# Coordinate bands, one distance product and a reordered group tail in a fused attention and graph-network kernel

**Trace summary.** How to read it: one execution, slowest core, us unless ns; L and a number is a source line. 1 busy time by engine, 2 the same in 40 slices (tenths; PEclk the granted TensorE clock), 3 DMA queues, 4 the chain that set the end, 5 groups by cost and what they waited for, 6 DMA issues and landing times. The chain is left out here.

```text
span 622.7 us, 14938 instructions
## 1 busy us (share of the span) xinstructions
PE 566.6 (91%) x4922; PEld 505.7 (81%) x4922; DVE 459.2 (74%) x968; ACT 478.1 (77%) x1550; POOL 469.1 (75%) x338
## 2 busy tenths in 40 slices
PE   3564899999999999999999999999999999999995
PEld 2453888889898888888898888888898888888884
DVE  3683588787887878787887878787887878776444
ACT  2374696969787896969797897969697887959541
POOL 6948186978979696978979696978879696963150
PEclk9869699999999999999999999999999999999998
DMA  6919181826446281926345281917355371900000
GB/s 202 228 59 192 61 179 35 204 63 172 91 132 121 93 177 34 207 63 173 81 143 111 102 168 34 213 58 179 75 151 102 113 140 35 220 20 12 8 20 17
DMA packets 51532, 69.85 MB, mean 112 GB/s; under 512 B 4537, under 2 KB 38992, under 8 KB 47280
## 3 DMA queue, kind: packets, MB, share of 16 engines
q1 hardware_dynamic: 51504, 69.50, 46.1%
HBM read 48.32 MB, written 20.97 MB: 111 GB/s over the span
## 5 line engine op out<-in xcount | busy, mean ns | idle before, releaser
L539 ACT ACTIVATE prob<-prob,minus_max 128x128 f32<-128x128 f32 x512 | 198.2, 397 | 10.9 <-DVE minus_max L779 10.9
L418 POOL TENSOR_TENSOR prob<-prob,neg 128x1024 f32<-128x1024 f32 x64 | 157.9, 2467 | 5.0
L414 POOL TENSOR_TENSOR prob<-adj_t,we 128x1024 f32<-128x1024 f32 x64 | 124.0, 1938 | 14.1 <-PE ps_t L1096 9.4
L539 ACT ACTIVATION_READ_ACCUMULATOR prob<-prob,minus_max 128x1 f32 x512 | 100.2, 196 | 0.0
L779 DVE TENSOR_REDUCE minus_max<-prob 128x8 f32<-128x1024 f32 x64 | 77.7, 1215 | 1.2
L1096 PE MATMUL ps_t<-ident,prob 128*128 128x128 f32 x512 | 69.0, 278 | 2.0 <-ACT probT L550 2.0
L550 ACT ACTIVATE probT<-ps_t 128x512 f32<-128x512 f32 x128 | 69.0, 595 | 0.0
L737 DVE TENSOR_TENSOR prob<-ps_s,prob 128x1024 f32<-128x1024 f32 x48 | 57.8, 1203 | 14.1 <-PE ps_s L1007 14.0
L1096 PEld LDWEIGHTS ps_t<-ident,prob 128*128 128x128 f32 x512 | 57.6, 142 | 8.9 <-issue 3.4
L477 POOL TENSOR_TENSOR late<-ghn,late 128x512 f32<-128x512 f32 x15 | 24.3, 1619 | 39.2 <-issue 36.6
L1108 PE MATMUL ps_s<-probT,v_pad 128*32 128x128 f32 x1024 | 39.2, 278 | 14.9 <-ACT probT L550 14.9
(11 more groups left out here) (217 smaller groups left out, 1731.3 us busy)
## 6 DMA issues: line engine op xcount, KB each, us to landing
Q<-qk_dram SPq DMA_DIRECT2D x64, 256.0 KB, 4.4
qk_dram<-q_split SPq DMA_DIRECT2D x16, 512.0 KB, 2.8
qk_dram<-k_split SPq DMA_DIRECT2D x16, 512.0 KB, 3.5
K<-qk_dram SPq DMA_DIRECT2D x32, 256.0 KB, 7.5
K<-qk_dram SPq DMA_DIRECT2D x64, 128.0 KB, 8.0
xt<-in_x_dram SPq DMA_DIRECT2D x16, 256.0 KB, 4.1
adj_t<-in_adj_dram SPq DMA_DIRECT2D x16, 256.0 KB, 2.7
xr<-in_x_dram SPq DMA_DIRECT2D x16, 256.0 KB, 2.8
```

Source lines behind the costliest of these rows:

```text
L414: gp.tensor_tensor(prob[:, b], adj_t[:, parity, b].unsqueeze(1).broadcast_to([P, H, P]), we[:, :].unsqueeze(2).broadcast_to([P, H, P]), AL ...
L418: gp.tensor_tensor(prob[:, b], prob[:, b], neg[:, b].unsqueeze(1).broadcast_to([P, H, P]), ALU.add).then_inc(edge_made, 1)
L539: last = nc.scalar.activation(prob[:, b, h], prob[:, b, h], ACT.Exp, bias=minus_max[:, b, h:h + 1], accum_out=sums[:, b, h:h + 1])
```

**Timings so far.**

- median of 3 runs: 627.23 us (626.77 to 627.74)
- profiled execution: 624.51 us, span 622.7 us
- mean granted TensorE clock: 0.973
- TensorE (PE) busy: 566.6 us, 91%
- ScalarE (ACT) busy: 478.1 us, 77%
- GpSimd (POOL) busy: 469.1 us, 75%
- VectorE (DVE) busy: 459.2 us, 74%
- DMA: 69.85 MB, mean 112 GB/s

**Task.**

```python
# 64 matrices x[b] of 128 rows by 128 features, adj[b] of 128 by 128
h = relu(layernorm(x))
x = x + attention(h, edge=adj, mask=adj) @ W_o.T      # 8 heads of 16, softmax over masked scores
h = relu(layernorm(x))
# graph block on h, mask = adj
c = relu(bn2(conv17(relu(bn1(conv1(hT))))) + hT)      # 17 taps along the rows
s = h @ w_se.T + b_se                                 # 3 coordinates for each row
dist = sum(s*s)[:, :, None] + sum(s*s)[:, None, :] - 2 * s @ s.T
A = exp(-dist) * adj
n = A @ relu(h @ w_msg.T + b_msg)
gi, gh = concat(c, n) @ w_ih.T + b_ih, h @ w_hh.T + b_hh
r, z = sigmoid(gi_r + gh_r), sigmoid(gi_z + gh_z)
x = x + (1 - z) * tanh(gi_n + r * gh_n) + z * h
```

**Patch.** Each group's 3 coordinates were one three-part product over 512 columns, from which ScalarE made U (coordinates and squares) in 3-row strips, and two DMAs moved strips to V. Now four fp32 matmuls with 32 output rows each put 24 rows of coordinates of each matrix into one of four partition bands of a 128-column tile, ahead of the odd taps; a ScalarE activation and nine VectorE operations make U and a block-structured V, and one fp32r product of 512 columns stands behind the third flip. VectorE takes the odd and even taps' sums straight from PSUM, two operations each. The distance exponential writes back to PSUM and stands behind the third probT copy. The neighbour sum (nmp) moves behind the last pair tap, ghn ahead of the first weighing, weigh 2 and 3 ahead of the next group's scores; the gates take the high parts of n and c first and their low parts last. Orders on VectorE, ScalarE and GpSimd follow. The setup computes the row selectors once (`pick_rows`, a dozen small VectorE operations), and loads the coordinate weights to 24 rows with a broadcast.

```diff
-        ps_hT, ps_ghn = bank[0], bank[2]
+        ps_hT, ps_ghn, ps_z = bank[0], bank[2], bank[2]
...
-        ps_adjT, ps_s3, ps_v = bank[4], bank[4], bank[5]
+        ps_adjT, ps_v = bank[4], bank[5]
+        ps_coord, ps_u, ps_v_side, ps_s3 = (bank[7][:, i * P:(i + 1) * P] for i in range(4))
...
-        ps_conv1, ps_dist, ps_nmp, ps_z = (bank[7],) * 4
+        ps_conv1, ps_dist, ps_nmp = (bank[7],) * 3
...
-                if has(t - 1):
-
-                    groups(sp, u_made, t - 1)
-                    sp.dma_start(V[0:3, :, :], U[0:3, :, :]).then_inc(v_rows, 16)
-                    sp.dma_start(V[64:67, :, :], U[32:35, :, :]).then_inc(v_rows, 16)
...
+                    groups(gp, h2_made, l)
+                    groups(gp, y_made, l - 1)
+                    gp.tensor_tensor(res[:, :], h2[:, 1 - q], shift12[:, 1:2].to_broadcast([P, G * P]),
+                                     ALU.add).then_inc(res_made, 1)
...
-                elif has(t + 2):
+                if has(t):
+                    groups(gp, var2_made, t)
+                    gp.tensor_tensor(rstd2[:, :], ve2[:, :], minus_half[:, :], ALU.pow).then_inc(rstd2_made, 1)
...
-                if has(l - 1):
-                    groups(act, cand_made, l - 1)
-                    nc.scalar.activation(nn[:, :], cand[:, :], ACT.Tanh, bias=vec[:, V_IH + 2:V_IH + 3]
-                                         ).then_inc(nn_made, 1)
...
+                if has(l - 1):
+                    groups(act, cand_made, l - 1)
+                    nc.scalar.activation(nn[:, :], cand[:, :], ACT.Tanh, bias=vec[:, V_IH + 2:V_IH + 3]
+                                         ).then_inc(nn_made, 1)
...
-                if has(l):
-                    groups(act, s_full, l)
-                    groups(act, dist_full, l - 1)
-                    count(act, v_rows, 32 * l)
-                    for row, f in ((0, ACT.Identity), (32, ACT.Square)):
-                        last = nc.scalar.activation(U[row:row + 3, :, :].rearrange("p b n -> p (b n)"),
-                                                    ps_s3[row:row + 3, :], f, bias=se_bias[row:row + 3, :])
-                    last.then_inc(u_made, 1)
...
+                    groups(act, s_full, l)
+                    groups(act, odd_taken, l)
+                    groups(act, coord_split, l - 1)
+                    nc.scalar.activation(coord_scaled[:, :], ps_s3, ACT.Identity, bias=pick[:, 6:7], scale=pick[:, 4:5]
+                                         ).then_inc(coord_made, 1)
...
-                if has(l):
-                    groups(act, odd_full, l)
-                    groups(act, odd_added, l - 1)
-                    nc.scalar.activation(odd[:, :, :], ps_odd, ACT.Copy).then_inc(odd_made, 1)
...
                 exp(t, 2)
-                if has(l):
-                    groups(act, dist_full, l)
-                    groups(act, AT_made, l - 1)
-                    nc.scalar.activation(near[:, :], ps_dist, ACT.Exp, scale=2.0).then_inc(near_made, 1)
...
                 if has(l):
-                    groups(act, nmp_full, l)
-                    groups(act, gin_full, l - 1)
-                    nc.scalar.activation(n_hi[:, :], ps_nmp, ACT.Copy).then_inc(n_hi_made, 1)
+                    groups(act, dist_full, l)
+                    groups(act, AT_made, l - 1)
+                    nc.scalar.activation(ps_dist, ps_dist, ACT.Exp, scale=2.0).then_inc(near_made, 1)
...
+                    groups(act, nmp_full, l)
+                    groups(act, gin_full, l - 1)
+                    nc.scalar.activation(n_hi[:, :], ps_nmp, ACT.Copy).then_inc(n_hi_made, 1)
...
-                    exp(p, 0)
+                    exp(p, 0, range(0, H // 2))
+                if has(l):
+                    groups(act, y_made, l)
+                    groups(act, gin_full, l - 1)
+                    nc.scalar.activation(c_hi[:, :], y[:, :], ACT.Relu).then_inc(c_hi_made, 1)
+                if not opening:
+                    exp(p, 0, range(H // 2, H))
...
-                def even_columns():
+                def odd_sums():
+
+                    if has(l):
+                        groups(dve, odd_full, l)
+                        groups(dve, res_made, l)
+                        groups(dve, c_lo_made, l - 1)
+                        groups(dve, c_hi_made, l - 1)
+                        V_.scalar_tensor_tensor(odd_res[:, :, :], ps_odd[:, :, 1:HALF + 1], minus_scale[:, :],
+                                                res_halves[:, :, :, 1], ALU.mult, ALU.add)
+                        V_.scalar_tensor_tensor(y_halves[:, :, :, 0], ps_odd[:, :, 0:HALF], scale12[:, 1:2],
+                                                res_halves[:, :, :, 0], ALU.mult, ALU.add).then_inc(odd_taken, 1)
+
+                def even_sums():
 
                     if has(l):
                         groups(dve, even_full, l)
-                        groups(dve, odd_made, l)
-                        V_.tensor_tensor(odd_sub[:, :, :], ps_even, odd[:, :, 1:HALF + 1], ALU.add)
-                        groups(dve, c_lo_made, l - 1)
-                        groups(dve, c_hi_made, l - 1)
-                        V_.tensor_tensor(y_halves[:, :, :, 0], ps_even, odd[:, :, 0:HALF], ALU.add
-                                         ).then_inc(odd_added, 1)
-                        groups(dve, odd_added, l)
-                        groups(dve, res_made, l)
-                        V_.scalar_tensor_tensor(odd_res[:, :, :], odd_sub[:, :, :], minus_scale[:, :],
-                                                res_halves[:, :, :, 1], ALU.mult, ALU.add).then_inc(odd_res_made, 1)
-                    denominator(t, 3)
-                    if has(l):
-                        V_.scalar_tensor_tensor(y_halves[:, :, :, 0], y_halves[:, :, :, 0], scale12[:, 1:2],
-                                                res_halves[:, :, :, 0], ALU.mult, ALU.add)
+                        groups(dve, odd_taken, l)
+                        V_.scalar_tensor_tensor(odd_res[:, :, :], ps_even, minus_scale[:, :], odd_res[:, :, :],
+                                                ALU.mult, ALU.add)
+                        V_.scalar_tensor_tensor(y_halves[:, :, :, 0], ps_even, scale12[:, 1:2], y_halves[:, :, :, 0],
+                                                ALU.mult, ALU.add).then_inc(odd_added, 1)
...
                 if has(l - 1):
+                    groups(dve, one_z_made, l - 1)
+                    V_.tensor_scalar(rz[:, 1], rz[:, 1], 0.5, 0.5, ALU.mult, ALU.add).then_inc(z_made, 1)
...
+                    odd_sums()
                     add_edge(t, 2)
                     row_max(t, 2)
                     denominator(t, 1)
                     add_edge(t, 3)
                     row_max(t, 3)
+                    if has(l):
+                        groups(dve, coord_made, l)
+                        groups(dve, odd_taken, l)
+                        V_.scalar_tensor_tensor(ps_coord, ps_s3, se_bias[:, :], coord_scaled[:, :], ALU.add, ALU.mult)
+                        V_.scalar_tensor_tensor(coord_hi[:, :], ps_s3, se_bias[:, :], coord_scaled[:, :],
+                                                ALU.add, ALU.mult).then_inc(coord_split, 1)
+                        groups(dve, coord_split, l)
+                        V_.tensor_scalar(ps_u, ps_coord, kind[:, 1:2], pick[:, 2:3], ALU.mult, ALU.add)
+                        V_.tensor_scalar(ps_v_side, ps_coord, kind[:, 4:5], pick[:, 3:4], ALU.mult, ALU.add
+                                         ).then_inc(coord_picked, 1)
+                        groups(dve, coord_picked, l)
+                        groups(dve, dist_full, l - 1)
+                        V_.scalar_tensor_tensor(U[:, :], coord_hi[:, :].bitcast(F32), pick[:, 0:1], ps_u, ALU.mult, ALU.add)
+                        for b in range(G):
+                            rows = slice(BAND * b, BAND * b + BAND)
+                            last = V_.scalar_tensor_tensor(V[rows, b], coord_hi[rows, :].bitcast(F32), pick[rows, 1:2],
+                                                           ps_v_side[rows, :], ALU.mult, ALU.add)
+                        last.then_inc(uv_made, 1)
                     denominator(t, 2)
-                if has(l):
-                    groups(dve, near_made, l)
-                    groups(dve, adjT_made, l)
-                    V_.tensor_tensor(AT[:, :, :].rearrange("p b n -> p (b n)"),
-                                     AT[:, :, :].rearrange("p b n -> p (b n)"), near[:, :], ALU.mult
-                                     ).then_inc(AT_made, 1)
+                even_sums()
...
-                even_columns()
-                if has(l):
-                    groups(dve, n_hi_made, l)
-                    groups(dve, gin_full, l - 1)
-                    V_.tensor_tensor(n_lo[:, :], ps_nmp, n_hi[:, :].bitcast(F32), ALU.subtract
-                                     ).then_inc(n_lo_made, 1)
+                denominator(t, 3)
+                if has(l):
```

(169 more changed lines are left out.)

47 lines of the change are left out of this document (17 added, 30 removed).

**Forecast.** TensorE was taken to set the pace. Products (1.1 us) and waits (0.3 us) save 1.4 us per group, 22 us over 15 to 16 groups; 627.2 - 22 + 1.5 for the last group gives about 607 us, range 599 to 619.

**After the run.** The edit cost 2.6% of the run time.

The changed kernel takes 643.38 us (642.18 to 644.35) against 627.12 us, ratio 1.0261 with a 95% interval of 1.0241 to 1.0282: 2.6% slower, where 3.2% faster was forecast. The profiled execution has a span of 640.3 us against 622.7 us; the clock is the same (0.972 against 0.973).

The account below looks back on a forecast made before the run.

Parts of the forecast that it names:

- TensorE sheds 1.1 us of products per group: Coordinate and distance products on TensorE: 1.58 us becomes 0.49 us per group, about 1.1 us saved.
- So what TensorE sheds comes off the time, unless a helper engine now binds.: Steady stretch: TensorE, busy 34.08 of 34.90 us per group, sets the pace, so its savings shorten the time.
- Waits: TensorE's 0.82 us wait ahead of the second weighing halves, part returns at flip 3; net gain 0.3 us per group.
- VectorE about even: VectorE per group: two slow SBUF sums become PSUM ones near 0.5 us, nine small coordinate operations added; about even.
- The strongest way to the other side: Late coordinate chain and neighbour sum add TensorE waits of 1.5 us or more per group; 630 us; slower given 0.08.
- The half on the neighbour sum: Part of the 630 us rival: the late neighbour sum and its splits arrive late at the gates; not priced separately.
- The half on the coordinates: Part of the 630 us rival: the coordinate chain arrives late at the distance product; not priced separately.
- The last group pays 1.5 us: End of the kernel: neighbour sum after all pair taps, its splits in the open, costs about 1.5 us once.

**Why the prediction was wrong.**

The forecast was 607 us, 599 to 619; the kernel took 643.4 us. The main cause: the new order put TensorE work and a wait into the stretch behind flip 3 (the transposes of the exponentials of a group's fourth matrix), where each counts in full, and took work out of the stretches ahead of it, where other engines hold TensorE up and most of the time came back as waits. Behind the spread product, which follows flip 3, the period grew by 1.55 us (0.89 us for the neighbour sum, which had stood ahead of flip 3, and 0.62 us for a wait on ScalarE's copy of ghn, which frees the bank of the first gate product). From the transposes of adj to the spread product TensorE had 1.64 us less of products (0.69, 0.89 and 0.82 us out, 0.53 and 0.23 us in) and an old wait of 1.04 us less, yet these stretches got only 0.82 us shorter (23.93 to 23.11 us). With the rest, 0.05 us, the period went from 34.87 to 35.65 us. With ghn copied ahead of n_hi alone the kernel took 632.9 us, with two pair taps moved ahead of flip 3 alone 633.1 us, and with both 623.5 us, a little under the 627 us of before.

- *TensorE sheds 1.1 us of products per group: the coordinate and distance products shrink from 1.58 to 0.49 us.* Near: they became 0.59 us, coordinates 0.36 us instead of the 0.26 estimated, distance 0.23 us as said. But the product ahead of the narrow ones grew from 0.81 to 0.98 us, so the new coordinates cost 0.53 us in all and the saving was 0.82 us. The coordinate records write 32 columns each. The Trainium skill (TensorEngine Tiling (Array Packing), Key Properties) says that different tiles can load weights and multiply in parallel; the rows agree, with eight such records started within 0.36 us where eight full ones took 0.89 us.
- *"So what TensorE sheds comes off the time, unless a helper engine now binds."* This step failed. TensorE's share of 34.08 us in 34.90 us is an average over stretches with different limits, and whether a helper binds was asked of the whole period's sums alone. In the changed kernel, with 0.46 us of the ghn product left out ahead of flip 3, the period stayed at 35.66 us; with 0.45 us of the neighbour sum left out behind it, it fell to 35.22 us. The prediction summed the products of the period without asking on which side of flip 3 each ends up, and put the neighbour sum's move at nothing but for the last group. The 0.69 us of the old coordinate product gave next to nothing either (that stretch went from 4.38 to 4.31 us): the next product, q, waits 0.62 us for VectorE's candidate, which comes 3.48 us into the period where it came at 3.37. (No products were left out of the kernel before, so how its own stretches would have answered isn't shown.)
- *Waits: half of the 0.82 us goes, some comes back at flip 3, 0.3 us net gain.* This term failed too. The old wait went wholly, 1.04 us from start to start (0.82 in the bracket), and the wait at flip 3 came, 0.59 us. But there were four new waits, 2.4 us from start to start, not one, so the waits cost 1.35 us net where 0.3 us was to be gained. Of these the wait for ghn counts in full (0.63 us when taken away). The one for VectorE's even sums costs nothing: with it taken away the kernel took 644.2 us.
- *VectorE about even.* Too low: it went from 28.00 to 29.80 us per period. 1.12 us of these 1.80 are one operation that takes 1.54 us instead of 0.42 (last section). The nine small coordinate operations ran from 337.23 to 340.31 us, some 3 us. They stand ahead of the even sums and so make the pair taps wait, which costs nothing.
- *The strongest way to the other side: coordinates and neighbour sum arrive late, 1.5 us or more of new waits per group, 630 us.* It named the right direction, at a price too low. The half on the neighbour sum came true in part: it costs by its place and through the ghn copy queued behind its split. The half on the coordinates did not: the distance product starts without a wait.
- *The last group pays 1.5 us.* Behind the last transposes of adj the program grew by 2.4 us. Of this 1.4 us lie ahead of the first gate product, which now waits 1.41 us for the low part of the neighbour sum, as the prediction had it; 1.0 us lies behind and wasn't priced.
- *Opening: not priced.* It grew by 3.7 us. The traces show two delays: the transposes of the parameters wait 2.95 us for the last small loads instead of 0.49 us and go on 2.3 us later, and the row selectors take VectorE from 33.40 to 35.30 us, directly ahead of the first edge sum. Neither was tried alone, so the split is read, not tested.

In sum, the period was to shorten by 1.4 us and lengthened by 0.78; copying ghn first and moving the two pair taps bring back 1.25 of these 2.2 us. The second of these fills idle time that the change made rather than undoing a step of it. Of the 0.9 us that remain, 0.62 us may be the candidate's wait ahead of the q product, which wasn't tried.

The Trainium skill (Perfetto Trace Analysis, Optimization Strategy) says that kernels can have several regimes in which the most-contended engine differs. The runs agree: within one period of this kernel the limit changes at flip 3, with 0.00 us gained for 0.46 us less work ahead of it and 0.43 us for 0.45 us behind it.

**What to carry to other kernels.**

Before counting a cheaper product as time, cut the period at the points where engines hand over, and ask for each stretch which engine has no gap there, and what the next product waits for once the cheaper one no longer hides it; work moved behind the hand-over costs in full, and work taken from ahead of it may give nothing. An in-order engine's copy that frees a bank belongs ahead of one that waits for a later product: this swap of two ScalarE lines alone was worth 10 us. A pair of runs that leave out the same amount of work on either side of a hand-over tells the two kinds of stretch apart at once.

**What the runs showed of the hardware.**

A VectorE operation over SBUF alone took over three times as long when it started just behind a GpSimd operation. In the kernel before, the two scalings of z follow the one of r without a gap, and GpSimd's product of ghn and r, which needs r, runs 1.67 us beside them:

```profile
313.05 0.42 DVE L909 TENSOR_SCALAR late<-late 128x512 f32<-128x512 f32 x1
313.38 0.42 DVE L917 TENSOR_SCALAR late<-late 128x512 f32<-128x512 f32 x1
313.60 1.67 POOL L477 TENSOR_TENSOR late<-ghn,late 128x512 f32<-128x512 f32 x1 [2.65 <-issue]
313.72 0.42 DVE L918 TENSOR_SCALAR late<-late 128x512 f32<-128x512 f32 x1
```

In the changed kernel VectorE is idle earlier, takes r at once, and has to wait for z; GpSimd starts 0.02 us ahead of it:

```profile
321.58 0.43 DVE L966 TENSOR_SCALAR late<-late 128x512 f32<-128x512 f32 x1 [0.72 <-ACT late L660]
322.14 1.27 POOL L481 TENSOR_TENSOR late<-ghn,late 128x512 f32<-128x512 f32 x1 [2.43 <-issue]
322.16 1.54 DVE L974 TENSOR_SCALAR late<-late 128x512 f32<-128x512 f32 x1 [0.15 <-ACT late L663]
```

The operation takes 1.54 us instead of 0.42 and ends 0.3 us behind GpSimd's. So it is in all 15 groups of the changed kernel that have GpSimd's product beside it. In the last two of the kernel before, too, GpSimd starts 0.02 us ahead, and the scaling takes 1.54 and 1.53 us. The Trainium skill (SBUF — State Buffer, SBUF: two separate sides) says that VectorE and GpSimd share a port pair as an exclusive lock, which whichever starts first holds for the whole instruction; for VectorE it names operations in a two-port mode or with two SBUF inputs. The changed kernel's row agrees. In the kernel before it is GpSimd's product that is longer, by 0.40 us (1.67 against 1.27), as if it waited for both scalings, though the second is recorded 0.12 us behind its start.

The operation stands ahead of the candidate (L832), but little of TensorE's wait can come from it: between the two VectorE takes h_lo, whose input ScalarE has ready at 323.30 us and which starts at 323.62, and the candidate as a whole starts only 0.11 us later in its period than before.
